# Attention block with a small linear layer: warming cut from 22 to 8 transposes, first x on two queues, setup steps and PSUM banks rearranged

### What does this kernel compute?

```python
x = x + _L0_conv_ref(_ln_c(x), gamma, beta, Wqkv, bqkv, Wproj, bproj)
t = _to_tokens(x)
t = t + _L0_ffn_ref(_ln_t(t), qidx, scales, W)      # y = t @ dequant(qidx, scales).T @ W.T
x = _from_tokens(t, x)

# in _L0_conv_ref
t = (t - mu) * jax.lax.rsqrt(var + EPS) * gamma + beta
t = t @ Wqkv.T + bqkv
S = jnp.einsum('bhqd,bhkd->bhqk', Q, K) / scale
A = jax.nn.softmax(S, axis=-1)
O = jnp.einsum('bhqk,bhkd->bhqd', A, V)
O = O @ Wproj.T + bproj
```

### Which lines change?

- The first warming goes from 18 transposes to 8, the second (4) goes.
- x of batch 0 is loaded in two halves, one issued by SyncE and one by ScalarE, ahead of ScalarE's small loads.
- The norms of batches 2 and 3 (CENTRE, VARIANCE) come earlier and all use XB; KQ of batch 1 and 3, VALUES and BPV move too. The centring of batch 3 waits for the norm of batch 2, no longer for V of batch 2.
- V of batch 0 goes to E's first bank ahead of the variance of batch 1; the copy of wx_t moves from VectorE to ScalarE.
- The maxima of score 3 go to E's second bank.
- GpSimd picks 11 table entries, not 9, ahead of the mask of batch 1, and does the largest addition of picks ahead of the mask of batch 2.
- VectorE transposes the attention output of batches 0 and 1 ahead of the maxima of the step, no longer behind them.
- The exponential scores 28 and 29 go to M's banks and 30 and 31 to E's; scores of unit 14 come ahead of the feed-forward of batch 1.
- At the end, the centring and feed-forward of batch 2 move behind attention halves, and the six last VectorE operations are put in another order.

```diff
-        CENTRE = {2: 2, 6: 3}
-        VARIANCE = {3: 2, 8: 3}
-        KQ = {1: 1, 4: 2, 10: 3}
-        VALUES = {2: 1, 6: 2, 12: 3}
-        WX, BPV, W2, JOIN = 0, 1, 9, 14
+        CENTRE = {1: 2, 4: 3}
+        VARIANCE = {2: 2, 6: 3}
+        KQ = {2: 1, 4: 2, 8: 3}
+        VALUES = {3: 1, 6: 2, 10: 3}
+        WX, BPV, W2, JOIN = 0, 8, 9, 14
         OUT = {10: 0, 14: 1}
...
         HQ = T // 2
-        bank_xc = lambda b: XB if b in (1, 2) else XA
+        bank_xc = lambda b: XB if b else XA
...
         bank2 = lambda b: M2 if b == 2 else XB
-        last_bank = (XB[:, :, :].rearrange("p a q -> p (a q)"), E[:, 0, :])
-        last_x1 = (last_bank[0][:, HQ:2 * HQ], E[:, 1, 0:HQ])
-        last_y = (last_bank[0][:, 3 * HQ:4 * HQ], E[:, 1, HQ:2 * HQ])
+        last_bank = (XB[:, :, :].rearrange("p a q -> p (a q)"), M[:, 0, :])
+        last_x1 = (last_bank[0][:, HQ:2 * HQ], M[:, 1, 0:HQ])
+        last_y = (last_bank[0][:, 3 * HQ:4 * HQ], M[:, 1, HQ:2 * HQ])
+
+        def max_bank(n):
+
+            return E[:, 1, :] if n == 3 else M[:, (n if n < 3 else n - 1) % NM, :]
+
+        def exp_bank(w):
+
+            return M[:, w % 2, :] if w in (2 * NU - 4, 2 * NU - 3) else E[:, w % NX, :]
...
         def _(sp):
-            sp.dma_start(xs[:, 0, :], x_v[0]).then_inc(x_in[0], 16)
+            sp.dma_start(xs[:, 0, 0:HQ], x_v[0][:, 0:HQ]).then_inc(x_in[0], 16)
             sp.dma_start(wqkv_n[:, :, :], wqkv.rearrange("(a p) c -> p a c", p=P)).then_inc(wqkv_in, 16)
...
                 store(b)
-            for h in range(2):
-                sp.wait_ge(last_ok, h + 1)
+            for h in (1, 0):
+                sp.wait_ge(last_ok, 2 - h)
                 sp.dma_start(out_v[L][:, h * HQ:(h + 1) * HQ], res[:, L, h * HQ:(h + 1) * HQ]).then_inc(stored, 16)
...
-            picks(0, 9)
+            def add_picks(halves):
+                for half in halves:
+                    pool.wait_ge(nf4_step, 1 + len(NF4) + {8: 0, 4: 1, 2: 2, 1: 3}[half])
+                    pool.tensor_tensor(pick[:, 0:half, :], pick[:, 0:half, :], pick[:, half:2 * half, :], ALU.add).then_inc(nf4_step, 1)
+
+            picks(0, 11)
             mask(1)
-            picks(9, len(NF4))
+            picks(11, len(NF4))
+            add_picks([8])
             mask(2)
-            n, half = 1 + len(NF4), len(NF4) // 2
-            while half:
-                pool.wait_ge(nf4_step, n)
-                pool.tensor_tensor(pick[:, 0:half, :], pick[:, 0:half, :], pick[:, half:2 * half, :], ALU.add).then_inc(nf4_step, 1)
-                n, half = n + 1, half // 2
-            pool.wait_ge(nf4_step, n)
+            add_picks([4, 2, 1])
+            pool.wait_ge(nf4_step, 1 + len(NF4) + 4)
             pool.tensor_tensor(lora_s[:, :, :], pick[:, 0, :].rearrange("o (j k) -> o j k", k=NF4_BLOCK),
...
             act.preload_act_table_set("natural_log_exp_and_others")
+            act.dma_start(xs[:, 0, HQ:T], x_v[0][:, HQ:T]).then_inc(x_in[0], 16)
             with nc.allow_non_contiguous_dma(reason="small vectors, one element per partition"):
...
                         act.wait_ge(pe_av, (w - NE) // 4 + 1)
-                    act.activation(ex[:, w % NE, :, :].rearrange("p t q -> p (t q)"), E[:, w % NX, :], ACT.Exp,
+                    act.activation(ex[:, w % NE, :, :].rearrange("p t q -> p (t q)"), exp_bank(w), ACT.Exp,
                                    scale=float(D) ** -0.5).then_inc(ex_ok, 1)
...
             rstd1(1)
-            keep_v(0, M[:, 2, 0:T])
-
-            def half_exponentials(w, h, bank):
+            keep_v(0, E[:, 0, 0:T])
+            act.wait_ge(pe_wx, 1)
+            act.activation(wx_t[:, :, :].rearrange("c a o -> c (a o)"), XB[:, 0, :], ACT.Copy).then_inc(wx_ok, 1)
+
+            def half_exponentials(w, h):
                 act.wait_ge(pe_s, w + 1)
...
                     act.wait_ge(pe_av, (w - NE) // 4 + 1)
-                act.activation(ex[:, w % NE, :, h * HQ:(h + 1) * HQ], bank.rearrange("p (t q) -> p t q", t=NT)[:, :, h * HQ:(h + 1) * HQ],
+                act.activation(ex[:, w % NE, :, h * HQ:(h + 1) * HQ], exp_bank(w).rearrange("p (t q) -> p t q", t=NT)[:, :, h * HQ:(h + 1) * HQ],
                                ACT.Exp, scale=float(D) ** -0.5).then_inc(ex_ok, 1)
...
                     keep_qk(KQ[s])
+                if s in CENTRE:
+                    square1(CENTRE[s])
                 if s in VALUES:
                     keep_v(VALUES[s], XA[:, :, :].rearrange("p a q -> p (a q)")[:, 0:T])
-                if s in CENTRE:
-                    square1(CENTRE[s])
                 if s in VARIANCE:
...
             exponentials(NU - 3)
+            half_exponentials(28, 0)
+            half_exponentials(29, 0)
             rstd2(1)
-            half_exponentials(28, 0, E[:, 0, :])
-            half_exponentials(29, 0, E[:, 1, :])
-            half_exponentials(30, 0, M[:, 0, :])
-            half_exponentials(31, 0, M[:, 1, :])
-            half_exponentials(28, 1, E[:, 0, :])
-            half_exponentials(29, 1, E[:, 1, :])
-            half_exponentials(30, 1, M[:, 0, :])
-            half_exponentials(31, 1, M[:, 1, :])
+            half_exponentials(30, 0)
+            half_exponentials(31, 0)
+            half_exponentials(28, 1)
+            half_exponentials(29, 1)
+            half_exponentials(30, 1)
+            half_exponentials(31, 1)
             square2(2)
...
                 dve.tensor_reduce(mx[:, u % 2, :, i],
-                                  M[:, n % NM, :].rearrange("p (t k) -> p t k", t=NT), AX_X, ALU.max,
+                                  max_bank(n).rearrange("p (t k) -> p t k", t=NT), AX_X, ALU.max,
                                   negate=True).then_inc(max_ok, 1)
...
                     block_turn(OUT[s + 2])
+                if s + 1 in OUT:
+                    turn_back(OUT[s + 1])
                 maximum(2 * s)
...
                 turn_maxima(s)
-                if s == WX:
-                    dve.wait_ge(pe_wx, 1)
-                    dve.tensor_copy(wx_t[:, :, :].rearrange("c a o -> c (a o)"), XB[:, 0, :]).then_inc(wx_ok, 1)
                 if s == BPV:
...
                     dve.tensor_copy(w2c_t[:, :], XB[:, 0, 0:C]).then_inc(w2c_ok, 1)
-                if s + 1 in OUT:
-                    turn_back(OUT[s + 1])
                 if s in VARIANCE:
...
             turn_back(2)
+            scaled(1)
             residual(2)
-            scaled(1)
...
-            def last_sum(h):
+            def last_x(h):
                 dve.wait_ge(pe_x1y, h + 1)
-                if h == 0:
-
-                    dve.wait_ge(ln2_ok, L + 1)
-                    dve.wait_ge(res_ok, 2)
                 dve.tensor_tensor(half(x1, h), last_x1[h], xb[:, h * HQ:(h + 1) * HQ], ALU.add).then_inc(x1_ok, 1)
+
+            def last_scaled(h):
                 dve.wait_ge(r2_ok, L + 1 + h)
...
+
+            def last_sum(h):
                 dve.wait_ge(x1_ok, L + 1 + h)
...
             scaled(2)
+            dve.wait_ge(res_ok, 2)
+            dve.wait_ge(ln2_ok, L + 1)
+            last_x(0)
+            last_scaled(0)
+            last_x(1)
+            last_scaled(1)
+            last_sum(1)
             last_sum(0)
-            last_sum(1)
...
             def centre(b):
-                pe.wait_ge(x_in[b], 16)
+                pe.wait_ge(x_in[b], 16 if b else 32)
                 if b == 0:
...
                 elif b == 2:
-                    pe.wait_ge(bpv_ok, 1)
+                    pe.wait_ge(wx_ok, 1)
                 elif b == 3:
-                    pe.wait_ge(v_ok, b)
+                    pe.wait_ge(xn_ok, b)
                 pe.matmul(bank_xc(b)[:, 0, :], cmat[:, :], xs[:, b, :], start=True, stop=True).then_inc(pe_xc, 1)
...
                         pe.wait_ge(q2_ok, u // 2 + 1)
-                    if u == 1:
-                        pe.wait_ge(v_ok, 1)
                 if v is not None:
...
                     w = 2 * v
+                    if v == 0:
+                        pe.wait_ge(v_ok, 1)
+                        pe.wait_ge(max_ok, 4)
                     pe.wait_ge(m_in[v % 2], 32 * (v // 2 + 1))
...
                             r = slice(32 * i, 32 * i + 32)
-                            if t == 0 and n + k >= NM:
-                                pe.wait_ge(max_ok, n + k + 1 - NM)
-                            last = pe.matmul(M[:, (n + k) % NM, t * T:(t + 1) * T], Q2[r, b, e, t::2],
+                            if t == 0 and n + k >= 4:
+                                pe.wait_ge(max_ok, n + k - NM + (1 if n + k >= 7 else 0))
+                            last = pe.matmul(max_bank(n + k)[:, t * T:(t + 1) * T], Q2[r, b, e, t::2],
                                              K1[r, b, e, :], start=True, stop=True)
...
                             r = slice(32 * i, 32 * i + 32)
-                            if t == 0 and NX <= w < 2 * NU - 2:
-                                pe.wait_ge(ex_ok, w + k + 1 - NX)
```

(59 more changed lines are left out.)

### Where does the old version spend its time?

How to read it: one execution, slowest core, us unless ns; L and a number is a source line. 1 busy time by engine, 2 the same in 40 slices (tenths; PEclk the granted TensorE clock), 3 DMA queues, 4 the chain that set the end, 5 groups by cost and what they waited for, 6 DMA issues and landing times.

```text
span 66.7 us, 1526 instructions
## 1 busy us (share of the span) xinstructions
PE 60.0 (90%) x555; PEld 41.8 (63%) x555; DVE 40.1 (60%) x101; ACT 33.3 (50%) x74; POOL 29.1 (44%) x48
## 2 busy tenths in 40 slices
PE   0999999999998999599999999999899999996900
PEld 0998598575755746347647666766656556885800
DVE  2200355894967776359896949929839904085470
ACT  5200449203459664454960754693836683906620
POOL 4907989101988999997300079404000003000400
PEclk9999999999999999999999999999999999999999
DMA  0876000000000000000000000000002000200031
GB/s 0 189 168 196 2 0 0 0 0 1 11 1 1 1 1 1 1 1 15 1 1 1 1 1 10 6 1 1 1 0 80 1 10 0 79 0 0 0 111 46
DMA packets 3262, 1.57 MB, mean 23 GB/s; under 512 B 1336, under 2 KB 3256, under 8 KB 3256
## 3 DMA queue, kind: packets, MB, share of 16 engines
q1 hardware_dynamic: 2528, 1.48, 7.8%
q10 hardware_dynamic: 696, 0.00, 0.5%
q0 software_dynamic: 32, 0.00, 0.0%
HBM read 0.92 MB, written 0.52 MB: 22 GB/s over the span
## 4 chain that ended last, share of the span: by engine, by line
PE 64%; issue 11%; DVE 11%; ACT 7%; POOL 2%; POOLq 1%; DVEq 0%
PE M L599 17%; PE E L609 8%; PE OB L623 7%; PE M L536 7%; PE XA L559 5%; DVE mx L417 4%; ACT ex L300 3%; PE XA L550 2%; PE XB L649 2%; PE XB L657 2%; PE XB L653 2%; PE XA L574 2%; PE XB L550 1%; PE XB L658 1%; PE E L671 1%
## 5 line engine op out<-in xcount | busy, mean ns | idle before, releaser
L417 DVE TENSOR_REDUCE mx<-M 128x2 f32<-128x512 f32 x32 | 20.7, 681 | 7.1 <-PE M L599 7.1
L300 ACT ACTIVATE ex<-E 128x512 f32<-128x512 f32 x28 | 15.2, 594 | 11.1 <-PE E L609 11.0
L599 PE MATMUL M<-K,Q 32*128 32x256 f32 x128 | 19.3, 403 | 0.0
L609 PE MATMUL E<-Q,K 32*128 32x256 f32 x120 | 18.9, 400 | 0.0
L599 PEld LDWEIGHTS M<-K,Q 32*128 32x128 f32 x128 | 12.3, 191 | 5.2 <-issue 3.6
L609 PEld LDWEIGHTS E<-Q,K 32*128 32x128 f32 x120 | 12.0, 184 | 1.2 <-issue 0.7
L204 POOL TENSOR_SCALAR pick<-qidx_f 128x128 f32<-128x128 f32 x16 | 10.3, 646 | 1.2
L225 POOL TENSOR_TENSOR res<-yr,x 128x256 f32<-128x256 f32 x3 | 2.2, 727 | 18.1 <-DVE yr L460 18.1
L210 POOL TENSOR_SCALAR K<-kq,keep,kb 128x256 f32<-128x256 f32 x6 | 3.3, 558 | 11.0 <-ACT kq L275 10.9
L623 PE MATMUL OB<-ex,vp 128*32 128x256 f32 x96 | 6.4, 385 | 0.0
L536 PE MATMUL M<-ident 128*128 128x128 f32 x22 | 4.7, 396 | 1.5 <-POOL ident L192 1.5
(11 more groups left out here) (145 smaller groups left out, 86.4 us busy)
## 6 DMA issues: line engine op xcount, KB each, us to landing
xs<-in_x_dram SPq DMA_DIRECT2D x4, 128.0 KB, 2.4
Q<-mxt SPq DMA_DIRECT2D x32, 1.0 KB
out_dram<-res SPq DMA_DIRECT2D x3, 128.0 KB, 1.7
wqkv_n<-in_L_conv_Wqkv_dram SPq DMA_DIRECT2D x1, 192.0 KB, 3.0
out_dram<-res SPq DMA_DIRECT2D x2, 64.0 KB, 1.5
qidx_i<-in_L_ffn_qidx_dram SPq DMA_DIRECT2D x1, 64.0 KB, 2.6
wproj_n<-in_L_conv_Wproj_dram SPq DMA_DIRECT2D x1, 64.0 KB, 2.4
wffn_n<-in_L_ffn_W_dram SPq DMA_DIRECT2D x1, 64.0 KB, 2.3
```

The lines of the kernel that those rows point to most:

```text
L300: act.activation(ex[:, w % NE, :, :].rearrange("p t q -> p (t q)"), E[:, w % NX, :], ACT.Exp, scale=float(D) ** -0.5).then_inc(ex_ok, 1)
L417: dve.tensor_reduce(mx[:, u % 2, :, i], M[:, n % NM, :].rearrange("p (t k) -> p t k", t=NT), AX_X, ALU.max, negate=True).then_inc(max_ok, 1)
L599: last = pe.matmul(M[:, (n + k) % NM, t * T:(t + 1) * T], Q2[r, b, e, t::2], K1[r, b, e, :], start=True, stop=True)
L609: last = pe.matmul(bank[:, t * T:(t + 1) * T], K1[r, bv, ev, t * P:(t + 1) * P], Q2[r, bv, ev, :], start=True, stop=True)
```

### How fast was the old version?

| | before |
|---|---|
| median of 3 runs | 68.66 us (68.34 to 68.75) |
| the profiled execution: its time, its span | 68.79 us, 66.7 us |
| TensorE matmul busy | 60.0 us (90%) |
| VectorE busy | 40.1 us (60%) |
| ScalarE busy | 33.3 us (50%) |
| GpSimd busy | 29.1 us (44%) |
| granted TensorE clock, every stretch | 1.00 |

### Faster or slower?

The kernel now needs 5.0% less time.

| | before | after |
|---|---|---|
| time, median | 68.50 us (68.08 to 68.75) | 65.85 us (64.90 to 66.73) |
| ratio, 95% interval | | 0.950 (0.940 to 0.959) |
| the same, a second series | 68.57 us | 64.82 us; 0.952 (0.945 to 0.959) |
| trace used below: its time, its span | 68.79 us, 66.7 us | 64.71 us, 62.6 us |

The ratios compare the fast executions of either kernel, those within 1.5% of its fastest: the changed kernel is 5% faster there, and 4% by the medians of the first series. Its executions lie in two groups, near 64.9 and near 66.7 us, and what sets the second group is part of the finding: the first trace of the changed kernel (span 64.5 us) belongs to it. The rows "after" are from the second trace (span 62.6 us), taken of the same kernel.

A forecast was written before the change was run, and what follows sets the result against it. TensorE was taken to bound the kernel, busy for 60.0 of 66.7 us. Start 1.6, middle 0.9 and end 0.6 summed to 3.1 us, so 68.7 becomes 65.6 us, between 64.4 and 67.2.

The forecast's parts named there:

- Start, forecast 1.6 us: Up to the first scores: ten fewer transposes end warming 2.3 us earlier; the chain moves about 1.6 us.
- Middle, forecast 0.9 us: Middle: waits of batch 3's centring and batch 1's output projection, together 1.15 us, of which 0.9 is counted.
- a discount: Middle: of the two waits' 1.15 us, only 0.9 us is counted as won.
- The first term: Middle: the centring of batch 3 no longer waits 0.68 us for ScalarE's copy of V.
- the second term: Middle: batch 1's output projection no longer waits 0.47 us for a VectorE transpose, which moves ahead of two maxima.
- The fourth maxima bank: First steps: relaxes a wait, about 0.1 us, which later keys of batch 1, masked on GpSimd, may give back.
- End, forecast 0.6 us: End: batch 2's centring, 0.70 us, leaves the last attention halves' way; VectorE's division chain starts about 0.6 us earlier.
- The way to be slower: Start: less warming drops the clock to 1.2 GHz, doubling about 5 us of TensorE's work: 70.5 us; slower has chance 0.06.

### Why was the prediction right?

The forecast was 65.6 us with a range of 64.4 to 67.2 us; the change measured 65.85 us at the median, 64.8 us where TensorE's clock rose early. Direction and range held; that the median lies so near the forecast is in part luck, as it stands between two groups, near 64.9 and 66.7 us. The largest single cause of the gain is the shorter warming: with both warmings put back and all else as changed, the first scores began at 11.11 instead of 9.29 us and the span grew from 62.6 to 64.4 us, so 1.8 of the 4.1 us of span come from it (1.35 us by the medians). The rest came from the middle (1.2 us), the end (0.9 us) and 0.1 us more of the start.

- **Start, forecast 1.6 us: right in kind, too small.** The forecast said that x lands long before the warming ends, which the trace bore out: with 8 transposes the centring of x began at 3.27 us, straight behind them, 2.14 us earlier. From these it took off 0.7 us for a wait on the QKV weights and for later bias loads. Both are there, but cost 0.32 us: from the centring to the first variance it is 1.85 us with 8 transposes (3.27 to 5.12 us) and 1.53 us with 18 (5.41 to 6.94 us), and 4.17 us from there to the first scores in both. That is the whole 1.82 us that the two warmings are worth, and as the second part is unchanged, the four later transposes cost nothing in these traces. The weights alone, turned from 4.26 us on at 0.23 us each, would have cost about 0.15 us, an estimate from the rows. What sets the 0.32 us last is ScalarE, which issues the bias loads until 4.64 us and squares the centred x only then:

```profile
2.17 2.47 ACTq L267 DMA_DIRECT2D bin<-in_L_conv_bqkv_dram  x3
...
4.69 0.38 ACT L271 ACTIVATE sq<-XA 128x256 f32<-128x256 f32 x1 [2.67 <-PE XA L566]
```

  The issue of half of x stands ahead of them on ScalarE since the change, 0.40 us, so loading x in two halves may cost more than it brings; no run put it back alone. The other 0.13 us by which the first scores came earlier than before (1.95 us in all) are there with both warmings put back.
- **Middle, forecast 0.9 us: about right, by other shares.** It was made of 0.68 us for the centring of batch 3 that no longer waits for ScalarE's copy of V, 0.47 us for the output projection of batch 1 that no longer waits for VectorE's transpose, less a discount. The first term was undersized: from the attention of step 5 to step 7 the way shortened from 5.44 to 4.52 us, 0.92 us, and with that centring behind the copy of V again it was 5.44 us again, 0.76 us of it the wait. The second was oversized, and is the step that failed: from the attention of step 13 to that of step 15 it took 5.53 us before and 5.44 us after, 0.09 us gained. The 0.47 us stood on a row of TensorE's weight loads, which run beside the matmuls. The matmuls themselves went on meanwhile: from the last score matmul to the projection it is 0.44 us before (46.50 to 46.94 us) and 0.30 us after (43.43 to 43.73 us), so only 0.14 us could be won. The scores of that step give 0.05 us of it back, as the rows below show. Work moved between steps goes into the rest: the way from step 7 to 9 grew by 0.29 us, as the keys of batch 3 went into it, and that from step 11 to 13 shrank by 0.44 us, as its values left it; the way from step 9 to 11, which lost the keys and took in the values, is the same within 0.02 us.
- **The fourth maxima bank, forecast 0.1 us with a possible loss, not in the sum: not isolated.** From the first scores to the attention of step 5 it took 12.40 us before and 12.32 us after, but the centring of batch 3 moved into this stretch and the later keys and values of batch 1 moved within it. With that centring back in step 6 the stretch took 11.96 us. No run put the bank back alone.
- **End, forecast 0.6 us: right in mechanism, incomplete.** From the first attention half to VectorE's first transpose of the last batch it took 2.36 us before and 1.58 us after, 0.78 us gained. With the centring of batch 2 alone put back between the attention halves, the third half began 0.85 us later relative to the first and the kernel took 65.66 us for 64.82 us. Two things were missed. From the attention of step 15 to the first attention half it took 6.18 us before and 5.50 us after: 0.68 us more gained. There the exponential scores of units 13 and 14 follow each other and take 1.59 us together, 1.37 and 1.06 us before; with the feed-forward put back between them units 14 and 15 became the neighbours, and the first half began at 52.22 us for 52.21 us. The new banks were in both, so what they give alone is open. On the other side 0.57 us was given back at the very end. The last VectorE sum ended 6.30 us behind the start of the first transpose of the last batch before and 6.59 us after; the feed-forward of batch 2 now stands ahead of the second half's centring, whose data was ready at 56.39 us and which began at 56.84 us. From that sum to the end of the span it is 1.94 us before and 2.22 us after, with the two last sums back to back and so the two last stores too. No run took these two apart.
- **The way to be slower: there, by another mechanism.** The forecast put 70.5 us on TensorE's clock falling while it waits for x and weights. It does not fall there, as it has not risen yet: with 8 transposes, three of six traces show it at full speed from 4.8 to 5.1 us on, the other three only from 10.2 to 10.9 us. The late rise costs 1.9 us, not 5 us: only the part of the chain that is TensorE's own doubles. It takes back all that the shorter warming had won. Beyond that, three untraced executions with 8 transposes took 68.74, 68.86 and 69.94 us at a mean granted clock of 0.948 or 0.949, for 0.986 or more in all others. At half speed that is some 7 us of their span, an estimate from these means. So times near the feared 70.5 us did occur, and no trace shows where their clock was low.

Where the second term went can be read on the timeline around the output projection of batch 1 (PE L649 before, PE L668 after). The kernel before, then the kernel after:

```profile
44.65 0.42 DVE L460 TENSOR_TENSOR yr<-XB,r 128x256 f32<-128x256 f32 x1 [1.24 <-ACT r L293]
...
44.99 1.28 DVE L417 TENSOR_REDUCE mx<-M 128x2 f32<-128x512 f32 x2
...
45.39 0.82 PE L599 MATMUL M<-K,Q 32*128 32x256 f32 x3
...
46.50 0.37 PE L609 MATMUL E<-Q,K 32*128 32x256 f32 x1
46.94 0.70 PE L649 MATMUL XB<-ot,wx_t 128*128 128x256 f32 x2
```

```profile
41.26 0.42 DVE L473 TENSOR_TENSOR yr<-XB,r 128x256 f32<-128x256 f32 x1 [0.53 <-ACT r L304]
...
41.60 0.43 DVE L458 STREAM_TRANSPOSE ot<-zn 128x256 f32<-128x256 f32 x1
...
41.96 1.25 DVE L430 TENSOR_REDUCE mx<-M 128x2 f32<-128x512 f32 x2
42.27 0.58 PEld L616 LDWEIGHTS M<-K,Q 32*128 32x128 f32 x3 [0.41 <-issue]
42.27 0.88 PE L616 MATMUL M<-K,Q 32*128 32x256 f32 x3
...
43.43 0.37 PE L628 MATMUL E<-Q,K 32*128 32x256 f32 x1
43.73 0.70 PE L668 MATMUL XB<-ot,wx_t 128*128 128x256 f32 x2
```

From the first score matmul to the last it is 1.11 us before and 1.16 us after: 0.05 us more. Relative to the score matmuls the maxima begin 0.40 us ahead before and 0.31 us ahead after, as the transpose now stands ahead of them on VectorE; that this later start is what the scores wait for is likely, but no run tested it. The wait of 0.47 us on the weight loads is gone, 0.14 us of it stood between matmuls, and 0.09 us reached the next step.

### What carries over to other kernels?

Warming that outlasts the landing of the first data sits on the critical path: compare when the first real matmul's data lands with when the warming ends, and take off what the next waits on the same chain add, here 0.32 us of 2.14 us. But look at the spacing of single matmuls over several traces before the warming is cut, as the median of a few executions can mix two paces, and a clock column can read full speed where the trace has no entry. And look on which row a wait stands: 0.68 us between matmuls came back as 0.76 us when its cause was put back, while 0.47 us on the weight loads, which run beside matmuls, was 0.14 us between matmuls and gave 0.09 us.

### What did the runs show of the hardware?

TensorE began every traced execution at about half pace and went over to full pace ahead of the first scores. With both warmings in place, the first 18 transposes started 0.23 us apart and the last four 0.11 us apart. The clock record's first entry, full speed, stands at 7.09 and 6.54 us in the two traces with 18 transposes, at 4.80, 5.12 and 5.13 us in three with 8, and at 10.15, 10.47 and 10.86 us in the other three with 8. One kernel, the changed one, is in both of the last groups. Ahead of its first entry the record holds nothing. That TensorE was then at its lower level, 1.2 for 2.4 GHz, is read from the spacing: two 128x256 products of the QKV projection started 0.85 us apart in the slower trace of the changed kernel (8.29 and 9.14 us) and 0.43 us apart where the record reads full speed (9.71 and 10.14 us, both warmings in place). The windows of the slower trace of the changed kernel:

```profile
5.10:7.10 2.00, 1.96 (x8) 1.79 (x8) 0.47 (x1) 0.67 (x2) 1.23 (x3) 1.00 0.66 166
7.10:9.10 2.00, 2.00 (x6) 1.54 (x7) 0.84 (x4) 0.60 (x2) 1.84 (x4) 1.00 0.00 0
```

The column of the granted clock reads 1.00, but only 6 matmul passes fall into the second 2 us. So this stretch is seen in the durations, and in where the clock record begins. Up to 5.1 us the rows of TensorE are alike within 0.13 us in either kind of execution; what chooses between them is not shown. The traces with the late rise come from two series, that of the changed kernel's first trace and that with the centring of batch 3 or of batch 2 put back; in the latter the kernel before, on the same chip, kept to 67.63 to 68.86 us. The Trainium skill, page "TensorE: Matmul & The Clock Gate", section "Part 1: The HAM clock gate (the "warmup" mystery)", says of the period over which activity is judged that "it doesn't reset when your kernel starts". By that rule the same code can meet either outcome, and the traces agree in that one kernel has its clock record start at 5.12 us in one execution and at 10.47 us in another. The same section of the Trainium skill lets the first matmuls of a kernel run at the lower level. The traces agree: 0.23 us per transpose at the start of all eight, 0.11 us in those that have more of them behind the record's first entry.

Score matmuls that use 32 rows each ran two units at a time when the units lay in different row groups and in free banks. Two units one behind the other, 16 matmuls, took 1.43 us to the start of the next product (50.16 to 51.59 us), where 8 alone took 1.06 us (50.52 to 51.58 us in the changed kernel); where the program issues the two units in turns, 16 took 1.08 us (20.53 to 21.61 us). The Trainium skill, page "TensorEngine Tiling (Array Packing)", section "Key Properties", says that different tiles can load weights and multiply in parallel; the 1.08 us for 16 matmuls, beside 1.06 us for 8, agree.

Open is what makes single executions of 68.7 to 72.1 us with 8 transposes: they were not traced. Three of them have a mean granted clock of 0.948 or 0.949. The fourth, 72.14 us, reads 1.00, and as time ahead of the record's first entry counts as full speed, a very late rise is not ruled out for it.
